# Attention inputs of a tile pair in one transfer per strip, a ring of three pairs, and a reordered stage end

**Trace summary.** How to read it: one execution, slowest core, us unless ns; L and a number is a source line. 1 busy time by engine, 2 the same in 40 slices (tenths; PEclk the granted TensorE clock), 3 DMA queues, 4 the chain that set the end, 5 groups by cost and what they waited for, 6 DMA issues and landing times.

```text
span 808.5 us, 22597 instructions; the slowest of 8 cores (789.9 to 808.5 us)
## 1 busy us (share of the span) xinstructions
PE 631.7 (78%) x9420; PEld 260.5 (32%) x9420; DVE 578.1 (71%) x782; ACT 409.7 (51%) x568; POOL 291.6 (36%) x215
## 2 busy tenths in 40 slices
PE   0000057799899989889899998699999998999992
PEld 0000022233333333333333333134444453444441
DVE  5388996799999999898899997764553453434522
ACT  0000005679898989788798997622322222222221
POOL 0000624348879777877868783000000000000000
PEclk9999999999999999999999999899999999999996
DMA  8899961235898988887989863203987878966557
GB/s 237 308 311 332 321 237 43 73 100 164 234 240 260 241 240 265 240 233 218 240 214 270 236 187 96 84 2 90 328 240 245 303 222 250 266 191 148 128 127 167
DMA packets 65584, 168.37 MB, mean 208 GB/s; under 512 B 12352, under 2 KB 16704, under 8 KB 65484
## 3 DMA queue, kind: packets, MB, share of 16 engines
q1 hardware_dynamic: 62940, 164.62, 70.6%
q10 hardware_dynamic: 2544, 2.32, 0.9%
HBM read 108.65 MB, written 58.25 MB: 206 GB/s over the span
## 4 chain that ended last, share of the span: by engine, by line
PE 49%; DMA 19%; DVE 12%; SPq 8%; issue 6%; ACT 4%; DVEq 0%
PE ps L800 28%; DMA xt<-x_dram 9%; PE ps L728 8%; DMA arena<-pooled_scratch 7%; PE ps L686 6%; DVE arena L939 4%; SPq L398 4%; DMA pooled_scratch<-sumT 3%; PE ps L749 3%; PE ps L760 2%; ACT arena L618 2%; DVE arena L1120 1%; SPq L361 1%; SPq L386 1%; DVE arena L1034 1%
## 5 line engine op out<-in xcount | busy, mean ns | idle before, releaser
L538 POOL TENSOR_TENSOR xt<-xt,arena 128x1024 f32<-128x1024 f32 x56 | 159.4, 2846 | 69.4 <-DVE arena L1034 69.3
L728 PE MATMUL ps<-arena,att_s 64*32 64x512 f32 x2048 | 130.1, 619 | 26.4 <-DMA arena<-pooled_scratch 22.5
L800 PE MATMUL ps<-xt,c_in 32*64 32x512 f32 (+1 forms) x2048 | 119.0, 591 | 5.9 <-DVE arena L1120 3.1
L664 PE MATMUL ps<-zeros,ident 128*128 128x512 f32 x52 | 27.2, 672 | 112.2 <-DVE arena L939 109.8
L654 ACT ACTIVATE arena<-ps 128x1024 f32<-128x1024 f32 x32 | 38.2, 1194 | 134.8 <-PE ps L800 134.4
L939 DVE BATCH_NORM_STATS2 arena<-xt 128x6 f32<-128x512 f32 x128 | 80.5, 682 | 29.5 <-DMA xt<-x_dram 28.8
L1034 DVE SCALAR_TENSOR_TENSOR arena<-arena,ps 128x1024 f32<-128x1024 f32 x64 | 77.6, 1216 | 26.7 <-ACT ps L628 25.0
L618 ACT ACTIVATE arena<-ps,px 64x512 f32<-64x512 f32 x128 | 87.4, 683 | 3.2
L1018 DVE TENSOR_REDUCE stat<-ps 128x32 f32<-128x1024 f32 x64 | 77.9, 1218 | 11.1 <-PE ps L749 11.1
L800 PE MATMUL ps<-xt,c_next 32*32 32x512 f32 (+1 forms) x2000 | 81.8, 610 | 3.4 <-issue 3.4
L1120 DVE TENSOR_TENSOR arena<-ps,arena 128x1024 f32<-128x1024 f32 x16 | 19.6, 1226 | 88.5 <-PE ps L800 80.7
(11 more groups left out here) (126 smaller groups left out, 770.8 us busy)
## 6 DMA issues: line engine op xcount, KB each, us to landing
xt<-x_dram SPq DMA_DIRECT2D x103, 512.0 KB, 17.4
arena<-pooled_scratch SPq DMA_DIRECT2D x256, 129.0 KB, 4.2
out_dram<-arena SPq DMA_DIRECT2D x64, 512.0 KB, 6.9
y_scratch<-xt SPq DMA_DIRECT2D x39, 512.0 KB, 7.1
xt<-y_scratch SPq DMA_DIRECT2D x39, 512.0 KB, 7.5
pooled_scratch<-zeros ACTq DMA_DIRECT2D x8, 260.0 KB
pooled_scratch<-statT SPq DMA_DIRECT2D x64, 16.0 KB
pooled_scratch<-sumT SPq DMA_DIRECT2D x64, 16.0 KB
```

What stands on the lines that cost most here:

```text
L538: pool.tensor_tensor(*y_terms(n), ALU.add).then_inc(y_done, 1)
L728: last = pe.matmul(att_banks(n)[s * C:(s + 1) * C, tile, :], att_s[lanes, n % 2, part, :], im[lanes, slot, s, part * SHIFTS:part * SHIFTS ...
L800: return pe.matmul(ps[out_lanes, bank, :].rearrange("p (t j) -> p t j", t=2)[:, :, to], weights, operand(kind, tile, 2, row, lanes, at), s ...
```

**Timings so far.**

| what | value |
|---|---|
| median of 3 runs | 816.47 us (812.99 to 860.42) |
| profiled execution, its own time | 810.31 us |
| its span, slowest core | 808.5 us (cores: 789.9 to 808.5) |
| granted clock of TensorE, mean by core | 0.970 to 0.981 |
| busy: PE, DVE, ACT, POOL | 78%, 71%, 51%, 36% of the span |
| TensorE idle ahead of the attention products, ended by a load of `im` | 22.5 us |
| loads of `im` | 256 of 129 KB, 4.2 us each from issue to landing |

**Computes.**

```python
def layer0(x):                                    # input: _gn(x)
    xb = x.reshape(B, C, hn, 2, wn, 2)
    gate = sigmoid((max(xb, (3, 5)) + mean(xb, (3, 5))) * mlp_w + 2 * mlp_b)
    product = (xb * gate).reshape(B, C, H, W)
    out = conv1x1(concatenate([product, x], 1), conv_w) + conv_b        # 64 -> 32 channels
    cm, ca = max(out, axis=1), mean(out, axis=1)
    att = conv7x7(concatenate([cm, ca], 1), convout_w) + convout_b      # 2 -> 32 channels
    return sigmoid(att) * out

x = x + layer0(_gn(x))
x = x + conv3x3(_gn(x), weight) + bias
```

**Change tried.** The loads of `im` cover both tiles of a pair (128 partitions) in one transfer per strip, 4 instead of 8 a pair, the first two once the pooled rows of the pair have landed, the other two once those of the next tile have. They stand ahead of the pooled store of the same step; `im` has three pair buffers instead of two, and the ring `mixed` 10 tiles instead of 12. The store of y is issued one step later, the load of x in the same step as before. The last eight additions are split by rows, the first row on GpSimd, the second on VectorE. At the stage end the last channel-maximum transpose stands ahead of the attention products of its step, the filler products (`keep_warm`) are fewer, partly half as wide and placed elsewhere, and the column sums and the second norm's bias stand in another order on VectorE. The rows of the mean for the image's border are written into `vsum`.

```diff
--- before.py
+++ after.py
@@ -43,8 +43,8 @@
 
 
 XRING = 26
-MRING = 12
-IMRING = 2
+MRING = 10
+IMRING = 3
 QUADS = TILES // 4
 VRING = 12
 
@@ -192,7 +192,6 @@
         hmax = sb("hmax", [P, 2, HW2])
         hsum = sb("hsum", [P, 2, HW2])
         vsum = sb("vsum", [P, W])
-        mean_row = sb("mean_row", [P, W])
         prod = sb("prod", [P, 2, N])
 
         ot = mixed[:, 0:8, :].rearrange("p (s j a) (b w) -> p s j (a b) w", s=2, j=2, b=2)
@@ -210,7 +209,7 @@
         ysq = sb("ysq", [P, TILES])
         pair_sums = arena[:, 10 * N:10 * N + VRING * W].rearrange("p (k w) -> p k w", k=VRING)
 
-        mrow, mrow2 = mean_row[:, :], hsum[:, 0, :]
+        mrow, mrow2 = vsum[:, :], hsum[:, 0, :]
 
 
         consts = sem("consts")
@@ -254,7 +253,7 @@
         sig_done = sem("sig_done")
         gated = sem("gated")
         y_done = sem("y_done")
-        y_late = sem("y_late")
+        y_late = sems("y_late_row", 2)
         sq_done = sem("sq_done")
         y_out = sems("y_out", XRING)
 
@@ -314,7 +313,8 @@
 
         def taps(k, s):
 
-            return bass.AP(pooled_d.tensor, (k * ROWS + 2 * s) * 2 * SROW, [[SROW, 2 * IM_ROWS], [1, SHIFTS], [1, IMW]])
+            return bass.AP(pooled_d.tensor, (2 * k * ROWS + 2 * s) * 2 * SROW,
+                           [[SROW, 2 * 2 * IM_ROWS], [1, SHIFTS], [1, IMW]])
 
         def pooled_there(eng, n):
             eng.wait_ge(pooled_out[n % 3], 32 * (n // 3 + 1))
@@ -322,9 +322,21 @@
         def wait_y(eng, n):
 
             if n in LATE_ADDS:
-                eng.wait_ge(y_late, LATE_ADDS.index(n) + 1)
+                for row in range(2):
+                    eng.wait_ge(y_late[row], LATE_ADDS.index(n) + 1)
             else:
                 eng.wait_ge(y_done, pool_adds(n) + 1)
+
+        def wait_y_row(eng, n, row):
+
+            if n in LATE_ADDS:
+                eng.wait_ge(y_late[row], LATE_ADDS.index(n) + 1)
+            else:
+                eng.wait_ge(y_done, pool_adds(n) + 1)
+
+        def y_row_terms(n, row):
+
+            return [terms[:, row, :, :] for terms in y_terms(n)]
 
         def y_terms(n):
 
@@ -347,6 +359,16 @@
                 eng.wait_ge(garg_first, n + 1)
             else:
                 eng.wait_ge(garg_done, n - EARLY + 1)
+
+        def load_taps(eng, pair, half):
+            slot = pair % IMRING
+
+
+            if half == 0 and pair >= IMRING:
+                eng.wait_ge(att_done, 2 * (pair - IMRING) + 2)
+            pooled_there(eng, min(2 * pair + 1 + half, TILES - 1))
+            for s in range(2 * half, 2 * half + 2):
+                eng.dma_start(im[:, slot, s, :], taps(pair, s)).then_inc(im_in[slot], 16)
 
         block = ctx.enter_context(nc.Block())
 
@@ -387,16 +409,6 @@
                 sp.wait_ge(sumT_done, n + 1)
                 sp.dma_start(sum_rows(n), sumT[0:P:8, n % 3, :]).then_inc(pooled_out[n % 3], 16)
 
-            def load_taps(n, half):
-                slot = im_slot(n)
-
-
-                if half == 0 and n // 2 >= IMRING:
-                    sp.wait_ge(att_done, 2 * (n // 2 - IMRING) + 2)
-                pooled_there(sp, min(n + half, TILES - 1))
-                for s in range(2 * half, 2 * half + 2):
-                    sp.dma_start(im[im_lanes(n), slot, s, :], taps(n, s)).then_inc(im_in[slot], 16)
-
             def store_y(n):
                 slot = n % XRING
 
@@ -428,21 +440,24 @@
                 sp.wait_ge(set_done[ODD], last_read(k) + 1)
                 sp.dma_start(xt[:, slot, :], y_d[k]).then_inc(y_in[slot], 16)
 
-            for step in range(TILES + 1):
-
-                if step < TILES:
-                    store_pooled(step)
-                if 0 <= step - 2:
-                    load_taps(step - 2, 1)
-                if 0 <= step - 1:
-                    load_taps(step - 1, 0)
+            for step in range(TILES - 2):
+
+                if step >= 2:
+                    load_taps(sp, (step - 2) // 2, (step - 2) % 2)
+                store_pooled(step)
                 for n in range(STORED):
-                    if paced(LAG_STORE, n) == step:
+                    if paced(LAG_STORE, n) == step - 1:
                         store_y(n)
+                for n in range(TILES - RESIDENT):
                     if paced(LAG_LOAD, n) == step:
                         load_x(n + RESIDENT)
-            load_taps(TILES - 1, 1)
-
+
+            load_taps(sp, TILES // 2 - 2, 0)
+            store_pooled(TILES - 2)
+            store_pooled(TILES - 1)
+            load_taps(sp, TILES // 2 - 2, 1)
+            load_taps(sp, TILES // 2 - 1, 0)
+            load_taps(sp, TILES // 2 - 1, 1)
 
             for q in range(QUADS):
                 sp.wait_ge(out_whole, q + 1)
@@ -536,6 +551,10 @@
                         wait_y(pool, n - 1)
                     pool.wait_ge(gated, n // 2 * 2 + 2)
                     pool.tensor_tensor(*y_terms(n), ALU.add).then_inc(y_done, 1)
+                elif n in LATE_ADDS:
+                    wait_y_row(pool, n - 1, 0)
+                    pool.wait_ge(gated, n // 2 * 2 + 1)
+                    pool.tensor_tensor(*y_row_terms(n, 0), ALU.add).then_inc(y_late[0], 1)
 
 
         @block.scalar
@@ -658,10 +677,10 @@
 
         @block.tensor
         def _(pe):
-            def keep_warm(count):
+            def keep_warm(count, width=W):
 
                 for _ in range(count):
-                    pe.matmul(ps_tr[:, 0, :], ident[:, :], zeros[:, 0:W], start=True, stop=True)
+                    pe.matmul(ps_tr[:, 0, 0:width], ident[:, :], zeros[:, 0:width], start=True, stop=True)
 
 
             pe.wait_ge(consts, 16 * SMALL_LOADS)
@@ -686,7 +705,18 @@
                 return pe.matmul(mix_banks(n)[64 * c:64 * c + 64, r, :], mix_s[lanes, part, lanes],
                                  rows[lanes, r * W:(r + 1) * W], start=part == 1, stop=part == 0)
 
+            def stat_rows(n):
+
+                pe.wait_ge(stat_done, n + 1)
+
+                pe.wait_ge(sumT_done, n + 1)
+                if n >= 1:
+                    pe.wait_ge(statT_done, n)
+                pe.transpose(ps_st, stat[:, n % 2, :], ident[:, :]).then_inc(st_done, 1)
+
             for step in range(STEPS):
+                if step - LAG_STAT == TILES - 1:
+                    stat_rows(TILES - 1)
                 n = step
                 if n < TILES:
                     slot = x_slot(n)
@@ -710,7 +740,7 @@
                 if 0 <= n < TILES:
                     slot = im_slot(n)
 
-                    pe.wait_ge(im_in[slot], 128 * (n // 2 // IMRING + 1))
+                    pe.wait_ge(im_in[slot], 64 * (n // 2 // IMRING + 1))
                     if n == 0:
                         pe.wait_ge(att_set, 1)
 
@@ -729,15 +759,8 @@
                                                  im[lanes, slot, s, part * SHIFTS:part * SHIFTS + W],
                                                  start=part == 0, stop=part == PARTS - 1)
                     last.then_inc(att_done, 1)
-                n = step - LAG_STAT
-                if 0 <= n < TILES:
-
-                    pe.wait_ge(stat_done, n + 1)
-
-                    pe.wait_ge(sumT_done, n + 1)
-                    if n >= 1:
-                        pe.wait_ge(statT_done, n)
-                    pe.transpose(ps_st, stat[:, n % 2, :], ident[:, :]).then_inc(st_done, 1)
+                if 0 <= step - LAG_STAT < TILES - 1:
+                    stat_rows(step - LAG_STAT)
                 n = step
                 if n < TILES:
 
@@ -763,16 +786,15 @@
 
 
             keep_warm(1)
-            for n in range(TILES - 2, TILES):
-
-                pe.wait_ge(sq_done, n)
-                keep_warm(2)
+            pe.wait_ge(sq_done, TILES - 2)
+            keep_warm(2)
             pe.wait_ge(agg_ready[1], 1)
             pe.matmul(ps_pary[:, 0:1], group[:, :], py[:, 0:1], start=True, stop=True).then_inc(par_mm[1], 1)
-            keep_warm(2)
+            pe.wait_ge(sq_done, TILES - 1)
+            keep_warm(1)
             pe.wait_ge(agg_ready[1], 2)
             pe.matmul(ps_pary[:, 1:2], group[:, :], py[:, 3:4], start=True, stop=True).then_inc(par_mm[1], 1)
-            keep_warm(2)
+            keep_warm(2, HW2)
             pe.wait_ge(agg_ready[1], 3)
             for dx in range(3):
                 last = pe.matmul(ps_pary[:, 2 + dx:3 + dx], c3_sum[:, dx, :, :].rearrange("c s o -> c (s o)"),
@@ -1050,26 +1072,26 @@
 
                     dve.wait_ge(gated, n + 1)
                     for tile in (n - 1, n):
-                        wait_y(dve, tile - 1)
-                        dve.tensor_tensor(*y_terms(tile), ALU.add).then_inc(y_late, 1)
+                        wait_y_row(dve, tile - 1, 1)
+                        dve.tensor_tensor(*y_row_terms(tile, 1), ALU.add).then_inc(y_late[1], 1)
 
 
             chain(dve.tensor_scalar(py[:, 7:8], py[:, 0:1], px[:, 8:9], None, ALU.add))
             chain(dve.tensor_scalar(py[:, 8:9], py[:, 7:8], py[:, 7:8], None, ALU.mult))
 
-            dve.wait_ge(att_done, TILES - 2)
```

(20 more changed lines are left out.)

**After the run.** Run time went down by 1.5%.

| | before | after |
|---|---|---|
| median of 10 runs | 817.47 us | 803.78 us |
| lowest | 809.57 us | 796.01 us |
| ratio, 95% interval | | 0.9853 (0.9805 to 0.9902) |

The kernel is faster by 1.5%, about 12 us; 2% lies outside of the interval.

What follows compares the result with a forecast made beforehand. TensorE (90 to 94% busy) and VectorE (92 to 96%) were taken to nearly share the attention stage's limit; 11 + 3 + 4 + 1 = 19 us from about 814 gave 795 us, range 784 to 808.

Steps and rivals of the forecast that it cites:

- The place ahead of the next pooled store lets the last inputs start a step sooner: Attention stage loads: with fewer transfers and a third pair buffer, nearly all 18.4 us of input waits would go.
- VectorE is the second limit, so not all of the waits turn into time: Attention stage: VectorE 96% busy leaves at most 3.6 us from 200 to 300 us, 7.7 us from 300 to 400.
- The 11 us of the steady part: Attention stage, over 300 us: time won from the 18.4 us of TensorE's input waits, taken as 11 us.
- 3 us at the last inputs: Stage end, last inputs landing at 510.2 us: half the load issues fall away, input wait worth 3 us.
- 4 us by fewer filler products: Stage end, around the group-mean product: fewer fillers started and one hidden behind VectorE, worth 4 us.
- Half of each late addition on GpSimd gives, with the sums, 1 us: Stage end: late additions split with GpSimd and sums moved into waits give 1 us more.
- The mixed ring of 10 costs nothing: Ring `mixed`: 10 tiles cost nothing, since the square freeing a buffer stands a step earlier on the same engine.
- The rival, a doubled last half that lands later (833 us): Attention loads: 2 us more on each of 12 waits, 24 us, less 5; chance of over 2% slower 0.03.

**Why the prediction was right in the time and wrong in a step.**

The forecast was 795 us with a range of 784 to 808, 19 us less than a before of 814. Measured were 803.78 us, ratio 0.9853 (0.9805 to 0.9902), 12 us less. The direction and the range held; the likeliest outcome, faster by over 2%, did not come. "Steady part" is here the stretch from the first to the last gate product, 63 steps of one tile each, in the mean of eight cores; "the first 3x3 product" is the first that reads tiles of x.

**Main cause of the gain.** Before, attention inputs came late since SyncE issues everything in one order and stood on the second pair buffer: between 150 and 480 us, where all of SyncE's waits here are taken, 23.6 to 29.0 us a core on attention products that still read it, with pooled stores behind, and TensorE waited 17.0 us a core for inputs. A third buffer, with `mixed` cut to 10 tiles to make room and nothing else of the change, took these waits of SyncE to 0.5 to 5.8 us, TensorE's waits for inputs to 7.2 us a core, and the time to 0.9923 (0.9884 to 0.9963) of before. All the changes to loads, rings and order without the new stage end gave 0.9867 (0.9788 to 0.9947), the new stage end without them 0.9997 (0.9938 to 1.0056). So the gain is that of the loads and rings. The ring's share is over half by these ratios (0.8 of 1.3%), but they come from two chips and their intervals overlap, so the share itself is not shown. What the halved number of transfers gives by itself, or the store of y issued a step later, was not run.

**"The place ahead of the next pooled store lets the last inputs start a step sooner": wrong, and the step that failed.** Loads placed there wait for the last pooled store to land, and the next pooled store, ready by then, waits behind them. SyncE spent 120 to 127 us a core on such landings. On one core its round of store, landing and two loads took 5.97 us in the mean, and up to 8.3 us, against a step of 5.58 us where no input is late. TensorE still waited 13.1 us a core where the forecast had nearly none. With only the order turned back, store first, SyncE waited for no landing, the input waits were 0.1 us a core, the steady part was 351.5 us against 355.8 us on the same chip for the change with the stage end of before and its own order, load first, and the whole kernel reached 0.9748 (0.9663 to 0.9834) of before. The forecast read only when a load could start, and not what the one queue could no longer do meanwhile.

**"VectorE is the second limit, so not all of the waits turn into time": right.** With no input wait left, either with the pooled store first or by loading the inputs of the pair before, which had long landed, the steady part was 351.5 us, VectorE 100% busy from 200 to 300 us. On one chip, from the kernel with only the new stage end to the one with the store first, 15.7 us of waits went and the steady part fell from 363.4 to 351.5 us, 11.9 / 15.7 = 0.76 us for each. The forecast's 11 of 18.4 us is 0.60: a fair size for all waits, of which the change removed only a part.

**The 11 us of the steady part: too much for the mean core.** It gained 4.6 us, and the four cores that enter the stage last 5 to 14 us, 8.5 us in the mean. The time goes by the slowest core, and before the four longest spans were those of these cores, which fits a total of 12 us against 8.6 for the mean core. That 12 us in place of 19 still lies in the range owes something to its width of 24 us.

**"3 us at the last inputs": too much.** From the last gate product to the last product with `mixed` the mean went from 28.6 to 27.4 us, 1.2 us less.

**"4 us by fewer filler products": a little high, and worked out from a misread row.** From the last square to the first 3x3 product it was 11.5 us and is 8.25 us, 3.3 us less. But the 5.47 us of fillers of the kernel before did not stand between the last square and the group-mean product, as the forecast has it. On core 6 of before they started at 524.53, 2.4 us ahead of the last square at 526.97, and VectorE, which had the sum of the squares at 528.66, waited 1.57 us for the group-mean product, so no more than that could be won there:

```profile
530.23 0.22 DVE L902 TENSOR_SCALAR py<-py,ps 128x1 f32<-128x1 f32 x1 [1.57 <-PE ps L771]
```

After, this wait is gone, and from the end of VectorE's next small operation to the reading of the second product it takes 0.5 us where it took 1.4. The two make 2.4 us of the gain. The time of the stage end alone, 0.9997 of before, neither shows nor denies these 0.3%.

**"Half of each late addition on GpSimd gives, with the sums, 1 us": the other way.** From the last product with `mixed` to the last square it takes 5.0 us where it took 4.5. Core 6 of after at that place (L557 and L1076 are the two halves of an addition, L652 is the square):

```profile
513.09 3.08 POOL L557 TENSOR_TENSOR xt<-xt,arena 128x512 f32<-128x512 f32 x2 [2.58 <-DVE arena L1056]
...
514.81 2.63 DVE L1076 TENSOR_TENSOR xt<-xt,arena 128x512 f32<-128x512 f32 x2 [0.21 <-DVE py L1069]
...
516.81 1.15 ACT L652 ACTIVATE arena<-xt,px 128x1024 f32<-128x1024 f32 x1 [1.86 <-DVE xt L1076]
```

The square starts 2.0 us after VectorE's first half addition started. With whole additions on VectorE, 1.22 us each, it started 1.3 us after.

**"The mixed ring of 10 costs nothing": right.** With that ring and no input waits VectorE was 100% busy, and nothing in the trace waited for a tile of the ring. The reason given, the square a step earlier, was not tested.

**The rival, a doubled last half that lands later (833 us): fell.** The loads of 258 KB took 4.0 us from issue to landing where those of 129 KB had taken 4.2. With the store first the last half is as large, and TensorE waited for it 0.1 us a core.

**What to carry to other kernels.**

Where one engine issues all transfers in order, as SyncE does here, try a load that must wait for a fresh store behind the next store, if that store is ready about when the landing is. In this kernel the landing then passed while the queue waited for statistics that it had to wait for anyway, and 120 to 127 us a core of waits for landings became none. Add up one round of such a queue (issues and every landing that it stands through) and hold it against the step; if it is longer, as 5.97 us was against 5.58 here, the queue holds the engines up. A filler or a product that stands on the chain of waits is worth only what the engine behind it waited for it, 1.57 us here of 5.47. And count a wait that is to go only after asking which of the change's parts removes it, since here one part gave it and another took some of it back.

**What the runs showed of the hardware.**

An addition of 128x512 numbers with both inputs in SBUF takes VectorE 0.7 us alone and up to 1.9 us beside a GpSimd addition. All durations of the split late additions on core 6 of after, min/median/max in ns, VectorE and GpSimd:

```profile
L1076 DVE TENSOR_TENSOR xt<-xt,arena x8: 692/700/1907, 495.9 to 516.8; 128x512 f32<-128x512 f32 x8
```

```profile
L557 POOL TENSOR_TENSOR xt<-xt,arena x8: 1494/1510/1523, 490.1 to 514.7; 128x512 f32<-128x512 f32 x8
```

Before, the whole tile on VectorE with GpSimd idle:

```profile
L1054 DVE TENSOR_TENSOR xt<-xt,arena x8: 1224/1226/1268, 504.1 to 525.7; 128x1024 f32<-128x1024 f32 x8
```

Three of the eight halves on VectorE ran beside one of GpSimd's and took 1.62, 1.65 and 1.91 us; the five that did not took 0.69 to 0.71 us. So half the work took VectorE longer than the whole had, wherever it ran beside GpSimd, and GpSimd's own halves took 1.49 to 1.52 us throughout. The Trainium skill (GPSIMD Engine Reference, Specifications) states that GpSimd shares its SBUF interfaces with VectorE, with contention for VectorE instructions that have two SBUF inputs; the trace agrees, in the half additions above and in the gate argument, also of two SBUF inputs, which varies from 418 to 2509 ns while GpSimd is 84% busy:

```profile
L916 DVE SCALAR_TENSOR_TENSOR hmax<-hsum,hmax x59: 418/677/2509, 145.4 to 475.5; 128x256 f32<-128x256 f32 x59
```

The nine of them that no GpSimd instruction overlaps took 418 to 422 ns, the other fifty 655 ns or more. So a part of the 100% that VectorE is busy is such stretched time, and the step of 5.58 us is that of a VectorE beside a busy GpSimd.

The changed kernel had a steady part of 362.5 us on one occasion and 354.4 us on another: occasions differed by more than most parts of this change.
